# RWKV and attention block with routed experts: VectorE's steps spread over the slots

**Profile.** One profiled execution on the slowest core, in us unless ns is written; L12 is line 12 of the kernel. 1 busy time (PEld: TensorE's weight loads), 2 busy tenths in 40 slices (PEclk: granted clock), 3 DMA queues, 4 the chain that ended last, 5 costly groups with the idle time before them and its releaser, 6 DMA issues.

```text
span 968.3 us, 16011 instructions
## 1 busy us (share of the span) xinstructions
PE 817.0 (84%) x5376; PEld 513.9 (53%) x5376; DVE 689.3 (71%) x1379; ACT 598.0 (62%) x1016; POOL 417.9 (43%) x496
## 2 busy tenths in 40 slices
PE   3668999878989998889989998989898888798782
PEld 2535455434555654345556555655565555368771
DVE  5468768887888788878896879687967576436533
ACT  2124446553887687357876887688768876475441
POOL 6535332535353446555533453456542233024354
PEclk9775788798899999598999999999999999599986
DMA  6601311990522200005232321053333820112232
GB/s 190 183 11 50 122 62 50 336 340 23 184 90 91 99 20 15 9 30 189 90 102 99 110 90 62 19 176 122 102 99 114 296 82 31 36 50 67 83 85 82
DMA packets 101967, 99.02 MB, mean 102 GB/s; under 512 B 7503, under 2 KB 88830, under 8 KB 101886
## 3 DMA queue, kind: packets, MB, share of 16 engines
q1 hardware_dynamic: 97790, 89.60, 29.2%
q0 software_dynamic: 4096, 8.40, 2.6%
HBM read 59.48 MB, written 38.49 MB: 101 GB/s over the span
## 4 chain that ended last, share of the span: by engine, by line
PE 47%; DVE 20%; ACT 19%; issue 8%; POOL 2%; DMA 1%; another core or an unknown queue 1%; SPq 1%; DVEq 0%; POOLq 0%; ACTq 0%
PE psV L1268 8%; PE psB L1256 8%; DVE QA L1557 7%; ACT PT L1037 6%; PE psY L1347 5%; PE psA L1116 4%; ACT H L1065 4%; PE psB L1240 3%; PE psA L1104 3%; PE psA L1169 3%; ACT L1065 3%; PE psA L1184 3%; PE psA L1337 3%; PE psB L1337 2%; DVE RW L1493 2%
## 5 line engine op out<-in xcount | busy, mean ns | idle before, releaser
L1557 DVE TENSOR_REDUCE QA<-psB 128x2 f32<-128x1024 f32 x256 | 312.1, 1220 | 129.1 <-PE psB L1240 120.1
L1037 ACT ACTIVATE PT<-psB 128x1024 f32<-128x1024 f32 x256 | 261.9, 1023 | 139.7 <-PE psB L1256 125.4
L1256 PE MATMUL psB<-Q,KT 32*128 32x512 f32 x512 | 135.6, 526 | 36.8 <-ACT PT L1037 22.1
L1240 PE MATMUL psB<-KT,Q 24*128 24x512 f32 x512 | 138.3, 534 | 26.0 <-DVE QA L1557 25.3
L1268 PE MATMUL psV<-PT,VA 128*32 128x512 f32 x1024 | 149.9, 660 | 0.3
L1347 PEld LDWEIGHTS psY<-WB,H 128*128 128x128 f32 x792 | 98.9, 197 | 36.2 <-ACT H L1065 23.5
L1347 PE MATMUL psY<-WB,H 128*128 128x128 f32 x792 | 110.9, 288 | 7.2 <-ACT H L1065 6.9
L857 POOL DMA_INDIRECT YG<-outs,IDX x64 | 64.4, 1006 | 116.0 <-ACT PT L1037 54.0
L1256 PEld LDWEIGHTS psB<-Q,KT 32*128 32x128 f32 x512 | 50.0, 192 | 120.2 <-ACT PT L1037 79.2
L844 POOL DMA_INDIRECT pairs<-ZM,IDX x64 | 65.3, 1020 | 60.2 <-ACT PT L1037 43.3
L1337 PE MATMUL psA<-MX,WB 128*128 128x128 f32 x536 | 70.4, 283 | 16.9 <-ACT H L1065 16.9
(11 more groups left out here) (200 smaller groups left out, 1414.8 us busy)
## 6 DMA issues: line engine op xcount, KB each, us to landing
WB<-w_rows SPq DMA_DIRECT2D x61, 578.0 KB
pairs<-XT SPq DMA_DIRECT2D x2, 5120.0 KB, 18.4
outs<-XT SPq DMA_DIRECT2D x2, 5120.0 KB, 33.7
XT<-pairs SPq DMA_DIRECT2D x99, 64.0 KB
outs<-YT SPq DMA_DIRECT2D x99, 64.0 KB
w_rows<-WB SPq DMA_DIRECT2D x8, 578.0 KB, 3.2
RW<-w_rows SPq DMA_DIRECT2D x8, 578.0 KB
RW<-in_L_attn_x_dram SPq DMA_DIRECT2D x8, 256.0 KB, 2.9
```

The costliest lines, as they stand in the source:

```text
L1037: act.activation(PT[:, (c % 2) * G + j:(c % 2) * G + j + 2, :], psT, ACT.Exp, scale=SCALE).then_inc(t_taken.sem, 1)
L1240: pe.matmul(dst[:, h, :], chunk(Q1[r, g, :], c), KT[r, g, :], start=True, stop=True).then_inc(s_full.sem, 1)
L1256: pe.matmul(psT[:, h, :], chunk(KT[r, g, :], c), Q2[r, g % 2, :], start=True, stop=True).then_inc(t_full.sem, 1)
L1557: dve.tensor_reduce(QA[:, c, g * G + j:g * G + j + 2, RM], plain(b, i), AX_X, ALU.max).then_inc(s_taken.sem, 1)
```

**Timings so far.**

| what | value |
|---|---|
| time, median of 3 runs | 967.3 us (965.51 to 967.96) |
| the profiled execution's own time | 970.01 us |
| its span | 968.3 us |
| TensorE busy | 817.0 us (84%) |
| VectorE busy | 689.3 us (71%) |
| ScalarE busy | 598.0 us (62%) |
| GpSimd busy | 417.9 us (43%) |
| chain that ended last | PE 47%, DVE 20%, ACT 19%, issue 8% |
| on that chain | DVE maximum L1557 7%, DVE reciprocal L1493 2% |

**Task.**

```python
x = x + rwkv(_layernorm(x), ...)
x = x + attention_and_experts(_layernorm(x), ...)

# rwkv
xa = _ln(x, ln0_g, ln0_b); xs = _shift(xa)
k = (xa * tm_k + xs * (1.0 - tm_k)) @ Wk        # head mixes: MK, MV, MR
v = (xa * tm_v + xs * (1.0 - tm_v)) @ Wv
r = sigmoid((xa * tm_r + xs * (1.0 - tm_r)) @ Wr)
wkv = _wkv(-exp(time_decay), time_first, k, v)   # out = (e1*aa + e2*v) / (e1*bb + e2)
x = x + r * wkv @ Wo
xc = _ln(x, ln1_g, ln1_b); xs = _shift(xc)
kv = square(relu((xc * cm_k + xs * (1.0 - cm_k)) @ Wck)) @ Wcv
rr = sigmoid((xc * cm_r + xs * (1.0 - cm_r)) @ Wcr)
return x + rr * kv                               # channel mix's sum

# attention_and_experts
h = _layernorm(x, ln1_g, ln1_b)
q, k, v = h @ Wq, h @ Wk, h @ Wv                 # 16 heads of 8
x = x + softmax(q @ k.T / sqrt(8)) @ v @ Wo      # per head, over 512 keys
m = _layernorm(x, ln2_g, ln2_b)                  # expert norm
wts, idx = top_k(softmax(m @ Wg), 2)             # 8 experts, hidden 512
return x + sum(wts * (gelu(m @ W1[e] + b1[e]) @ W2[e] + b2[e]))
```

**Patch.** Steps are moved between slots; nothing is added or removed, apart from a helper cut in two. On VectorE the two reciprocals go from slots 5.5 and 6 to 3 and 4, the product behind them from 6.5 to 6, channel mix's sum from 20 to 21 with its norm from 21.5 to 22, the queries' split from 23.5 to 24, the expert norm from 13.5 to 14, the second and third head mix from 26 to 27, and one of the arguments of the exponentials from 29 to 30. On TensorE and ScalarE the first transposes of the queries and their copy to SBUF go from slot 24 to 25.

```diff
--- before.py
+++ after.py
@@ -282,7 +282,7 @@
                 (11.5, "core", "qt3"), (14, "tail", "kk0"), (14.5, "post", "rows"), (15, "tail", "kk1"),
                 (15.5, "tail", "kk2"), (16, "post", "logits"), (17, "tail", "kk3"), (17.9, "core", "q2_2"),
                 (18, "tail", "rr"), (18.5, "post", "rank"), (19, "tail", "kv"), (22.5, "tail", "zh"), (23, "tail", "k"),
-                (23, "tail", "q"), (23.5, "tail", "kt0"), (24, "tail", "qt0"), (25.5, "head", "ZA"), (25.9, "core", "q2_3"),
+                (23, "tail", "q"), (23.5, "tail", "kt0"), (25, "tail", "qt0"), (25.5, "head", "ZA"), (25.9, "core", "q2_3"),
                 (26, "tail", "kt1"), (27, "head", "K"), (30, "head", "V"), (31, "head", "R"), (31, "tail", "qt1")]
         TILE_USES = [(3.5, "first", "x"), (5, "first", "h"), (5, "second", "h"), (5, "third", "h")]
         e_full = [sem(f"e_full_{i}") for i in range(1 + WIN)]
@@ -1069,7 +1069,7 @@
             TILE = {3.5: (tile_step(0, tile_rows),), 5.5: (tile_step(0, gelu), tile_step(1, gelu), tile_step(2, gelu),)}
             HEAD = {25: (head_rows,), 27.5: (head_k,), 30.5: (head_v,), 31: (head_r,), 31.5: (wkv_exps,)}
             TAIL = {10: (rows_1,), 14: (relu(0),), 15.5: (relu(1),), 16.5: (relu(2),), 17: (relu(3),), 18.5: (receptance,),
-                    22: (rows_2,), 23.5: (split_k, split_q,), 24: (take_kt(0), take_qt(0),), 26: (split_q3, take_kt(1),),
+                    22: (rows_2,), 23.5: (split_k, split_q,), 24: (take_kt(0),), 25: (take_qt(0),), 26: (split_q3, take_kt(1),),
                     31: (take_qt(1),)}
             CORE = {0.5: (take_kt(2),), 2: (take_qt(2),), 4: (take_v,), 9: (take_kt(3),), 12: (take_qt(3),)}
             POST = {6.5: (c_ctx,), 14.5: (c_norm,), 17: (c_gate,)}
@@ -1354,7 +1354,7 @@
             HEAD = {25.5: (head_rows,), 27: (head_k,), 30: (head_v,), 31: (head_r,)}
             TAIL = {7: (time_mix_out,), 10: (rows_1,), 14: (channel_mix_in(0),), 15: (channel_mix_in(1),),
                     15.5: (channel_mix_in(2),), 17: (channel_mix_in(3),), 18: (receptance,), 19: (channel_mix(0),),
-                    20: (channel_mix(2),), 22.5: (rows_2,), 23: (project_k, project_q,), 23.5: (turn_k(0),), 24: (turn_q(0),),
+                    20: (channel_mix(2),), 22.5: (rows_2,), 23: (project_k, project_q,), 23.5: (turn_k(0),), 25: (turn_q(0),),
                     26: (turn_k(1),), 31: (turn_q(1),)}
             CORE = {0: (turn_k(2), turn_q(2),), 3: (project_v,), 9.5: (turn_k(3),), 11.5: (turn_q(3),)}
             POST = {6.5: (c_ctx,), 7: (c_out,), 14.5: (c_norm,), 16: (c_logits,), 18.5: (rank,)}
@@ -1447,11 +1447,14 @@
                 dve.wait_ge(use(0, u).taken, use(0, u).after)
                 return dve.tensor_tensor(D[:, :], XA[:, 1:T + 1], XA[:, 0:T], ALU.subtract)
 
-            def head_mixes(b):
+            def head_mix_k(b):
                 if b == 0:
                     shift_first("ZA").then_inc(hd_ready.sem, 1)
                 dve.wait_ge(hd_ready.sem, hd_ready.at(b, 1))
-                for m, n in ((MK, "L0_attn_tm_k"), (MV, "L0_attn_tm_v"), (MR, "L0_attn_tm_r")):
+                mix(MK, "L0_attn_tm_k").then_inc(hmix_ready.sem, 1)
+
+            def head_mixes_vr(b):
+                for m, n in ((MV, "L0_attn_tm_v"), (MR, "L0_attn_tm_r")):
                     mix(m, n).then_inc(hmix_ready.sem, 1)
 
             def wkv_args(b):
@@ -1460,11 +1463,11 @@
                 own_h.link(dve.tensor_tensor_scan(PP[:, 1:T + 1], wrow[:, :], K[:, :], NEG, ALU.add, ALU.max))
                 dve.scalar_tensor_tensor(out=EE[:, 0, :], in0=PP[:, 0:T], scalar=wdec[:, 0:1], in1=PP[:, 1:T + 1],
                                          op0=ALU.add, op1=ALU.subtract)
+
+            def wkv_args_2(b):
+                own_h.begin(b, 2)
                 own_h.step(dve.scalar_tensor_tensor(out=DD[:, :], in0=K[:, :], scalar=col["L0_attn_time_first"],
                                                     in1=PP[:, 0:T], op0=ALU.add, op1=ALU.subtract))
-
-            def wkv_args_2(b):
-                own_h.begin(b, 3)
                 dve.tensor_tensor(EE[:, 1, :], K[:, :], PP[:, 1:T + 1], ALU.subtract)
                 own_h.wait()
                 dve.tensor_scalar(EE[:, 2, :], DD[:, :], 0.0, -1.0, ALU.max, ALU.mult)
@@ -1703,12 +1706,12 @@
                 last.then_inc(combined.sem, 1)
 
             TILE = {10: (tile_step(0, tile_out),)}
-            HEAD = {22.5: (head_stats,), 24.5: (head_norm,), 26: (head_mixes,), 29: (wkv_args,), 30: (wkv_args_2,)}
-            TAIL = {0.5: (wkv_bb,), 2: (wkv_aa,), 5: (wkv_n1,), 5.5: (wkv_recip(0),), 6: (wkv_recip(1),), 6.5: (wkv_out,),
-                    8: (stats_1,), 9: (norm_1,), 13: (mixes,), 20: (stats_2,), 21.5: (norm_2,), 23: (split_k,),
-                    23.5: (split_q,), 31.5: (split_q3,)}
+            HEAD = {22.5: (head_stats,), 24.5: (head_norm,), 26: (head_mix_k,), 27: (head_mixes_vr,), 29: (wkv_args,), 30: (wkv_args_2,)}
+            TAIL = {0.5: (wkv_bb,), 2: (wkv_aa,), 3: (wkv_recip(0),), 4: (wkv_recip(1),), 5: (wkv_n1,), 6: (wkv_out,),
+                    8: (stats_1,), 9: (norm_1,), 13: (mixes,), 21: (stats_2,), 22: (norm_2,), 23: (split_k,),
+                    24: (split_q,), 31.5: (split_q3,)}
             CORE = {}
-            POST = {7: (c_ctx,), 13.5: (c_norm,), 16: (c_gate,), 17: (c_top,), 18.5: (c_rank,), 22: (tile_map,)}
+            POST = {7: (c_ctx,), 14: (c_norm,), 16: (c_gate,), 17: (c_top,), 18.5: (c_rank,), 22: (tile_map,)}
             END = {30: (combine(0),), 46: (combine(1),)}
 
             def turn(n):
```

**Predicted.** TensorE was taken as busiest, with only its 57 us of waits for VectorE's maximum in reach; gains less costs gave about 0.3 us a turn, 2.3 us in eight, so 965.0 us, range 957.0 to 973.0 us.

**After the run.** Slower: a run takes 3.1% more time than it did.

The changed kernel takes 994.96 us (median of 10 runs, 989.22 to 1003.05) against 966.77 us for the kernel before on the same chips (955.32 to 969.04). The ratio is 1.031, with a 95% interval of 1.0265 to 1.035: it is slower by 28 us.

The account below looks back on a forecast made before the run.

Parts of the forecast that it names:

- The reach of the change: TensorE's waits for VectorE's maximum before the next score, 57 us over the run, are all the change can reach.
- the other side: Late queries' copy delays score, maximum and mixes; reciprocals delay context's copy and hidden layer: 975 us; chance of slower 0.24.
- The sum of the terms: Per turn, a gain of 0.5 to 1.9 us less a cost of 0.4 to 0.9 us, thus about 0.3 us.
- The channel mix's sum gives little: Moving channel mix's sum on VectorE gives little, as TensorE and ScalarE's gelu lead the chain there; no size of its own.
- The queries' copy costs up to 0.9 us a turn: At slot 25 ScalarE's copy follows the head rows' copy, so slot 26's first score waits: up to 0.9 us a turn.
- an earlier split of the queries: VectorE's split of the queries, taken as earlier, gives back part of the copy's cost of up to 0.9 us a turn.
- The reciprocals gain 0 to 0.5 us a turn: VectorE's reciprocals leave a crowded stretch, but the product behind them starts hardly sooner: 0 to 0.5 us gained a turn.
- The head mixes gain 0.5 to 1.4 us a turn: At slot 26 two of three VectorE mixes, 1.4 us, come one maximum later: 0.5 to 1.4 us gained a turn.

**Why the prediction was wrong.**

**The reach of the change.** The prediction read the reach of the change off TensorE's waits for VectorE's maximum, 57 us, and said that this was all it could touch. That step failed. These waits are still 57.4 us after the change. A step of VectorE also releases things other than the next score, and the loss came through those. The main cause is two late releases, of 11 us each: of a bank of psA (a buffer of two banks in PSUM that TensorE's products take in turn), by the product in channel mix's sum, and of the queries, by ScalarE's copy, which stood behind another one. The third part of the loss, 4.9 us, comes from the reciprocals. The prediction's forecast for the other side, 1 us a turn and 975 us, had the queries' copy and the reciprocals in it, but not the bank.

**The sum of the terms.** A gain of 0.5 to 1.9 us less a cost of 0.4 to 0.9 us is -0.4 to 1.5 us a turn, with its middle at 0.55 us; the prediction took 0.3 us. The slip is 2 us in the total and decides nothing: the terms themselves were wrong.

**The channel mix's sum gives little.** Wrong, and one half of the main cause. The prediction's reason was that TensorE and ScalarE's gelu lead the chain there; but the sum holds back just these two. Its first operation reads channel mix's result out of one of the two banks of psA and so frees it for the experts' first hidden tile in slot 21. Behind the maximum of slot 21 it frees it about 2 us too late: TensorE idles 1.99 us before the hidden tile and ScalarE 1.66 us before the gelu, in four of the turns. With the sum alone moved, the kernel took 979.33 us beside 968.15 us, a ratio of 1.015 (1.007 to 1.023); with the sum moved but that one product left in slot 20, 970.33 us beside the same 968.15 us. In the kernel before VectorE sits idle 1.14 us in front of it, and the change did end that idle time: the interval from slot 20 to 21 fell from 5.68 to 3.41 us. But that idle time cost nothing, as TensorE was busy in it, and the next interval grew from 2.98 to 6.60 us with the whole change, to 7.55 us with the sum alone. The Trainium skill, page "PSUM — Partial Sum Buffer", section "Summary: rules for kernel authors", says to evacuate the buffer promptly, on account of its small size. The 9.0 us between the two runs agree with the advice, with a bank handed on to another product as the reason.

**The later norm** behind the sum was not priced at all. In turn 3, where no hidden tile waits for the bank, slots 20 to 24 take 1.6 us more with the sum moved and 1.5 us more with the product put back to slot 20: TensorE waits there for the normed rows. With the product put back these slots take 3.7 us more over turns 0 to 6, the larger part of the 0.6% that is then left (interval 0.2 to 1.0%). Addition, statistics and norm moved together, so which of them it is stays open.

**The queries' copy costs up to 0.9 us a turn.** The mechanism was right and named: on ScalarE the copy stands behind that of the head rows. The size was not. The first score waited 0.97 us, a little above the bound, and its slot grew by 1.20 us. The prediction also counted on an earlier split of the queries to give part back, but the change moves the split later, from 23.5 to 24; there it adds to the head norm in front of one maximum and cost 0.46 us more. Together it is 1.66 us a turn, and with the queries' steps alone moved the kernel took 979.27 us beside 968.15 us, a ratio of 1.012 (1.004 to 1.020). With ScalarE's two copies exchanged besides, the ratio was 1.001 (0.997 to 1.005). So the later transposes are harmless in themselves; in the kernel with the queries alone moved ScalarE even idles 1.24 us in front of the head rows' copy, room enough for the queries' copy of 0.59 us. The Trainium skill, page "PSUM — Partial Sum Buffer", section "Engine vs sequencer instructions", states that ScalarE's queue is strictly first in, first out; the trace agrees, as the copy whose input was complete at 547.4 us began at 549.46 us, right behind the one ahead of it.

**The reciprocals gain 0 to 0.5 us a turn.** The wrong sign, with 4.9 us lost when they were moved alone. That the product behind them could not start sooner was right: with the whole change VectorE idled 11.6 us before it over the run, against 0.6 us. The prediction named the delay of the context's copy and the hidden layer by about 1 us, but only for the other side. In the trace of turn 4, with the reciprocals alone moved, slots 3 and 4 became 2.4 us longer and slot 5 became 1.9 us shorter; over slots 3 to 6 each of turns 0 to 6 took 0.1 to 1.8 us more. Slots 3 and 4 were among the shortest of the turn, 1.82 and 1.85 us with a maximum of 1.2 us in each, so they had no room for 1.75 us more. Also, GpSimd's sum of 2.55 us used to run beside the reciprocals and now runs behind them. Before the attention starts nothing hides that: the longest wait of TensorE for the product went from 15.7 to 18.0 us, and with the reciprocals alone moved the first maximum came at 65.8 us instead of 63.2 us, about half of their loss. Of the 3.7 us that the whole change loses before the first maximum, these are the larger part; with the queries alone moved it came 1.4 us late.

**The head mixes gain 0.5 to 1.4 us a turn.** The direction at slot 26 was right, the size wrong. Of the 1.4 us taken from between two maxima, 0.73 us came off that interval, since TensorE's score was then the one waited for, and 0.61 us went onto the next one: a gain of 0.12 us in turns 2 and 4. In turns 0, 1 and 3 the two intervals together grew by 0.35 us. With the sum and the queries put back, and so with the mixes still moved, the kernel took 971.56 us beside 966.35 us, no better than with the reciprocals alone.

**What to carry to other kernels.**

Before a step is moved later, list everything that it releases: the buffer it empties as well as the value it writes, and on which engine the next user stands. If only one operation of the step holds the scarce buffer, move the others and leave that one. When a step moves on two engines, look at what it now stands behind on each of them; here exchanging two copies was worth about 1.1% of the run. And a short slot is no free room: its length may already be the shortest that the loop through it allows.

**What the runs showed of the hardware.**

TensorE's clock fell after some waits of 2 us and not after others of the same length. With the sum alone moved, TensorE idled 1.99 us before the hidden tile of turn 4, and in the 3.2 us behind it the granted clock was 0.61 (between its two levels, 1.2 and 2.4 GHz, for part of the stretch each), against 1.00 before. The columns are: stretch, length, busy time of PE, PEld, DVE, ACT and POOL, granted clock, DMA share, GB/s.

```profile
527.00:530.30 3.30, 1.31 (x12) 0.73 (x10) 2.34 (x5) 2.31 (x2) 0.00 (x0) 1.00 0.39 149
530.30:533.50 3.20, 3.20 (x18) 3.20 (x19) 1.88 (x9) 1.19 (x5) 1.08 (x2) 0.61 0.40 120
```

In the kernel after, the same place has the same idle time, and the clock stayed up:

```profile
540.00:543.30 3.30, 1.31 (x11) 0.72 (x10) 2.31 (x5) 2.31 (x2) 0.00 (x0) 1.00 0.39 148
543.30:546.50 3.20, 2.75 (x22) 2.61 (x23) 1.91 (x9) 2.02 (x8) 1.05 (x2) 1.00 0.41 120
```

So the interval from slot 21 to 22 was 7.55 us with the sum alone and 6.60 us with the whole change. In turn 6 it was the other way about: 6.60 us at a clock of 1.00 with the sum alone, 7.56 us with the whole change, where the 3.2 us behind the wait had a clock of 0.59. Each of the two kernels has four such waits, of 1.99 to 2.01 us, and in each the clock fell at two of them, in turns 2 and 4 with the sum alone and in turns 5 and 6 with the whole change. Why it fell at some and not at others was not tested. A single turn can therefore differ by about 1 us between two kernels whose programs are the same there.

One reciprocal of 128x256 elements takes VectorE 1.75 us, as long as four `tensor_scalar` of 128x512 (0.41 to 0.42 us each).
